# A macaron block (FFN, state-space mixer, FFN) on eight cores: loads as contiguous arrays in order of use, identity and gate rows sent once, a longer warm-up, and new instruction orders

**Profiler page.** One profiled execution on the slowest core, in us unless ns is written; L12 is line 12 of the kernel. 1 busy time (PEld: TensorE's weight loads), 2 busy tenths in 40 slices (PEclk: granted clock), 3 DMA queues, 4 the chain that ended last, 5 costly groups with the idle time before them and its releaser, 6 DMA issues. The chain is left out here.

```text
span 109.9 us, 2153 instructions; the slowest of 8 cores (107.9 to 109.9 us)
## 1 busy us (share of the span) xinstructions
PE 98.1 (89%) x753; PEld 89.0 (81%) x753; DVE 83.6 (76%) x203; ACT 63.5 (58%) x125; POOL 41.1 (37%) x52
## 2 busy tenths in 40 slices
PE   6708999999947999979996999999999999999990
PEld 4407999998936999968895778998996899999990
DVE  0424959989969279998999899999999756836451
ACT  4006799968533495187698634959887700284600
POOL 5100240486087004059699045258704552000000
PEclk9999999999997699999999999999999999999999
DMA  2899999400000000000000000000000000000202
GB/s 83 81 226 327 281 396 289 174 0 0 3 0 0 0 9 0 0 0 0 6 0 0 0 0 3 0 6 0 3 0 0 6 0 0 0 0 6 95 0 95
DMA packets 2894, 5.74 MB, mean 52 GB/s; under 512 B 450, under 2 KB 1602, under 8 KB 2756
## 3 DMA queue, kind: packets, MB, share of 16 engines
q1 hardware_dynamic: 2884, 5.61, 17.8%
HBM read 5.08 MB, written 0.52 MB: 51 GB/s over the span
## 5 line engine op out<-in xcount | busy, mean ns | idle before, releaser
L260 PE MATMUL bank<-xt_hi,wa_hi 128*128 128x256 f32 x64 | 18.6, 309 | 0.0
L260 PE MATMUL bank<-wb_hi,hid_hi 128*128 128x256 f32 x64 | 18.4, 288 | 0.0
L260 PE MATMUL bank<-wb_lo,hid_hi 128*128 128x256 f32 x64 | 17.9, 280 | 0.0
L260 PE MATMUL bank<-wb_hi,hid_lo 128*128 128x256 f32 x64 | 17.9, 279 | 0.0
L472 ACT ACTIVATE hidf<-bank,prm 128x256 f32<-128x256 f32 x32 | 13.4, 472 | 7.5 <-PE bank L260 6.1
L260 PE MATMUL bank<-xt_hi,wa_lo 128*128 128x256 f32 x64 | 17.7, 297 | 0.0
L589 DVE SCALAR_TENSOR_TENSOR acc<-bank,prm,acc 128x255 f32<-128x255 f32 (+5 forms) x30 | 13.7, 470 | 2.5 <-ACT acc L573 2.4
L485 DVE TENSOR_TENSOR hid_lo<-hidf,hid_hi 128x512 fp32r<-128x512 f32 x14 | 11.4, 820 | 5.3 <-ACT hid_hi L479 5.3
L260 PEld LDWEIGHTS bank<-xt_hi,wa_hi 128*128 128x128 f32 x64 | 13.4, 209 | 0.4 <-issue 0.4
L260 PE MATMUL bank<-xt_lo,wa_hi 128*128 128x256 f32 x64 | 13.6, 296 | 0.0
L260 PEld LDWEIGHTS bank<-xt_hi,wa_lo 128*128 128x128 f32 x64 | 13.3, 208 | 0.0
(11 more groups left out here) (127 smaller groups left out, 230.9 us busy)
## 6 DMA issues: line engine op xcount, KB each, us to landing
stage_io<-in_win SPq DMA_DIRECT2D x1, 1152.0 KB, 11.7
stage_ab<-in_wa SPq DMA_DIRECT2D x4, 256.0 KB, 6.4
stage_ab<-in_wb SPq DMA_DIRECT2D x2, 512.0 KB, 8.1
X<-in_x SPq DMA_DIRECT2D x4, 128.0 KB, 4.4
stage_io<-in_wout SPq DMA_DIRECT2D x1, 512.0 KB, 12.9
out<-X SPq DMA_DIRECT2D x4, 128.0 KB, 1.9
cst<-in_cst SPq DMA_DIRECT2D x1, 384.5 KB, 12.3
wgr<-in_wg SPq DMA_DIRECT2D x1, 256.0 KB, 6.6
```

Source lines behind the costliest of these rows:

```text
L260: ins = pe.matmul(dst, lhs(a, k), rhs(b, k), start=begin and n == 0, stop=end and n == len(passes) - 1)
```

**Starting point.**

| quantity | before |
|---|---|
| time, median of 3 runs | 111.75 us (111.47 to 112.49) |
| the profiled execution's own time | 111.67 us |
| its span on the slowest core | 109.9 us |
| busy TensorE, VectorE, ScalarE, GpSimd | 98.1, 83.6, 63.5, 41.1 us |
| TensorE busy from 60 to 100 us | 39.86 of 40 us, 339 matmuls |
| VectorE busy from 38.5 to 80 us | 39.48 of 41.5 us |
| read from HBM | 5.08 MB |

**Reference program.**

```python
x = x + 0.5 * ffn(layernorm(x))        # x: (16, 256, 256) float32
x = x + mixer(layernorm(x))
x = x + 0.5 * ffn(layernorm(x))

def ffn(x):                             # two experts, hard choice per token
    top = argmax(softmax(x @ Wg.T))
    out0 = gelu(x @ W0a.T + b0a) @ W0b.T + b0b
    out1 = relu(x @ W1a.T + b1a) @ W1b.T + b1b
    return where(top == 0, out0, out1)

def mixer(x):                           # d_inner 512, 8 heads of 64, state 16
    gate, xBC, dt = split(x @ W_in)
    xBC = silu(causal_conv4(xBC) + conv_b)
    xs, B, C = split(xBC)
    dt = softplus(dt + dt_bias)
    h_t = h_{t-1} * exp(-dt * exp(A_log)) + (dt * x_t) B_t;  y_t = h_t C_t
    y = (y + D_skip * xs) * silu(gate)
    return (y * rsqrt(mean(y * y) + eps) * norm_w) @ W_out
```

**Change tried.** Each load becomes an array of its own in DRAM, laid out as it is read; W_in arrives in three loads with a semaphore each, where it was one. The identity is sent once (128 columns, where a block of 512 was sent) and ScalarE copies it four times side by side. The difference of the gate's two rows is made on one partition by VectorE and spread over the partitions by a TensorE product against a row of ones; before, both rows came in 128 copies and GpSimd subtracted them. The identity is loaded ahead of the first weights. The warm-up matmuls go from 17 and 6 to 27 and 13, and ScalarE's first activation, with its table load, moves to the head of its list. The PSUM fills and the lists of the four engines come in a new order.

```diff
-K_TRI = K_ID + 4 * P
+K_TRI = K_ID + P
...
+WI_LOADS = (2, 3, 4)
...
-        ident, ident4 = cst[:, K_ID:K_ID + P], cst[:, K_ID:K_ID + 4 * P]
+        ident, ident4 = cst[:, K_ID:K_ID + P], sb("ident4", 4 * P)[:, :]
...
-        wgr = sb("wgr", NEXP * D)
-        gprod = [wgr[:, D:2 * D], sb("gprod", D)[:, :]]
-        ones = sb("ones", 1)
+        wg_row, wgr = sb("gprod", NEXP * D), sb("wgr", D)
+        gprod = [wg_row[:, t * D:(t + 1) * D] for t in range(TPS)]
+        ones, ones_row = sb("ones", 1), sb("ones_row", P)
...
-        def pool_gate(g):
-
-            g.wait_ge(s_wg, 16)
-            g.tensor_tensor(wgr[:, 0:D], wgr[:, 0:D], wgr[:, D:2 * D], ALU.subtract).then_inc(gate_set, 1)
+        def dve_gate_row(v):
+
+            v.wait_ge(s_wg, 16)
+            v.tensor_tensor(wg_row[0:1, 0:D], wg_row[0:1, 0:D], wg_row[0:1, D:2 * D], ALU.subtract).then_inc(gate_row_set, 1)
+
+        def pe_gate_rows(pe):
+
+            dst, done = fill(pe, "WG")
+            pe.wait_ge(ones_set, 4)
+            pe.wait_ge(gate_row_set, 1)
+            pe.matmul(dst[:, 0:D], ones_row[0:1, :], wg_row[0:1, 0:D], start=True, stop=True).then_inc(done, 1)
+
+        def act_gate_rows(a):
+            src, done = filled(a, "WG")
+            a.activation(wgr[:, :], src[:, 0:D], ACT.Copy).then_inc(done, 1)
+
+        def act_ident4(a):
+
+            a.wait_ge(s_id, 16)
+            a.activation(ident4.rearrange("p (h n) -> p h n", h=4), ident.unsqueeze(1).broadcast_to([P, 4, P]),
+                         ACT.Copy).then_inc(ident4_set, 1)
...
         @block.sync
         def _(sp):
+            sp_x(sp, 0)
+            sp_x(sp, 1)
+            sp_identity(sp)
+            sp_wa(sp, 0)
+            sp_params(sp)
+            sp_wa(sp, 1)
+            sp_x(sp, 2)
+            sp_x(sp, 3)
+            sp_wa(sp, 2)
+            sp_wa(sp, 3)
+            sp_gate(sp)
+            sp_bias(sp)
+            sp_wb(sp, 0)
+            sp_wb(sp, 1)
+            sp_wi(sp, 0)
+            sp_consts(sp)
+            sp_wi(sp, 1)
+            sp_wi(sp, 2)
+            sp_wo(sp)
...
         @block.tensor
         def _(pe):
-            for n in range(0, 17):
+            for n in range(0, 27):
                 pe_warm(pe, n)
             pe_turn(pe, 0)
-            for n in range(17, 23):
+            for n in range(27, 40):
                 pe_warm(pe, n)
             pe_first(pe, 0, 0)
             pe_first(pe, 0, 1)
+            pe_turn(pe, 1)
+            pe_gate_rows(pe)
             pe_first(pe, 0, 2)
-            pe_turn(pe, 1)
             pe_first(pe, 0, 3)
-            pe_first(pe, 1, 0)
             pe_first(pe, 1, 1)
             pe_second(pe, 0, 0, 0)
+            pe_second(pe, 0, 0, 1)
+            pe_first(pe, 1, 0)
             pe_second(pe, 0, 1, 0)
-            pe_second(pe, 0, 0, 1)
...
             pe_first(pe, 1, 2)
-            pe_second(pe, 1, 0, 0)
+            pe_first(pe, 1, 3)
             pe_second(pe, 1, 1, 0)
             pe_turn(pe, 2)
-            pe_first(pe, 1, 3)
+            pe_second(pe, 1, 0, 0)
+            pe_second(pe, 1, 1, 1)
             pe_bcdt(pe, 0)
             pe_pair(pe, 0, 'X', 0)
             pe_dt(pe, 0)
-            pe_second(pe, 1, 1, 1)
...
         @block.scalar
         def _(a):
+            act_warm(a)
+            act_ident4(a)
+            act_xt_hi(a, 0)
             act_wa_hi(a, 0)
-            act_xt_hi(a, 0)
             act_wa_hi(a, 1)
-            act_warm(a)
+            act_hidden(a, 0, 0)
             act_wa_hi(a, 2)
-            act_hidden(a, 0, 0)
             act_wa_hi(a, 3)
             act_hidden_hi(a, 0, 0)
+            act_gate_rows(a)
+            act_xt_hi(a, 1)
...
             act_wi_hi(a, 2)
+            act_wi_hi(a, 3)
+            act_clip(a)
+            act_hidden(a, 1, 2)
             act_hidden_hi(a, 1, 1)
-            act_hidden(a, 1, 2)
-            act_wi_hi(a, 3)
+            act_wi_hi(a, 4)
             act_hidden_hi(a, 1, 2)
             act_xt_hi(a, 2)
-            act_clip(a)
...
             dve_normed(v, 0)
+            dve_xt_lo(v, 0)
             dve_wa_lo(v, 0)
-            dve_xt_lo(v, 0)
             dve_stats(v, 1, 0)
+            dve_wa_lo(v, 1)
             dve_stats(v, 1, 1)
-            dve_wa_lo(v, 1)
             dve_moments(v, 1)
+            dve_veps(v, 1)
+            dve_normed(v, 1)
+            dve_gate_row(v)
+            dve_wa_lo(v, 2)
+            hidden_lo(v, 0, 0)
+            dve_wa_lo(v, 3)
+            dve_xt_lo(v, 1)
...
             dve_veps(v, 2)
+            dve_masks(v, 1)
             dve_normed(v, 2)
             hidden_lo(v, 1, 1)
-            dve_masks(v, 1)
             dve_xt_lo(v, 2)
...
             pool_rstd(g, 0)
             pool_rstd(g, 1)
-            pool_gate(g)
             wb_lo(g, 2)
             wb_lo(g, 3)
             pool_wi_lo(g, 0)
             pool_wi_lo(g, 1)
+            pool_wi_lo(g, 2)
             pool_rstd(g, 2)
             hidden_lo(g, 1, 2)
-            pool_wi_lo(g, 2)
             pool_wi_lo(g, 3)
             hidden_lo(g, 1, 3)
             pool_rstd(g, 3)
+            pool_wi_lo(g, 4)
             pool_shift(g, 3)
             pool_wo_scale(g)
-            pool_wi_lo(g, 4)
...
```

More of the change, by code:

```diff
@@ L305, in wb_lo, with wi_load @@
                               ALU.subtract).then_inc(wb_lo_done[n // 2], 1)
+        def wi_load(n):
+            return next(k for k, last in enumerate(WI_LOADS) if n <= last)
         def act_wi_hi(a, n):
-            a.wait_ge(s_wi, 16)
+            a.wait_ge(s_wi[wi_load(n)], 16)
             cols = WI_PARTS[n]
@@ L938, in macaron, with sp_x, sp_identity, sp_params @@
         block = ctx.enter_context(nc.Block())
[L940 to L949, removed]
-            sp.dma_start(prm[:, :], params).then_inc(s_prm, 16)
[L951 to L955, removed]
+        xv = x.rearrange("(n p) d -> n p d", p=P)
+        ov = out.rearrange("(n p) d -> n p d", p=P)
+        def sp_x(sp, n):
+            sp.dma_start(X[:, n, :], xv[n]).then_inc(s_x[n], 16)
+        def sp_identity(sp):
+            sp.dma_start(cst[:, 0:P], ident_in).then_inc(s_id, 16)
+        def sp_params(sp):
+            sp.dma_start(prm[:, :], params).then_inc(s_prm, 16)
+        def sp_wa(sp, p):
+            cols = slice(p * n_wa // NPAIR, (p + 1) * n_wa // NPAIR)
+            sp.dma_start(st_wa[:, cols], wa[p]).then_inc(s_wa[p], 16)
+        def sp_gate(sp):
+            sp.dma_start(wg_row[0:1, :], wg).then_inc(s_wg, 16)
+        def sp_bias(sp):
             sp.wait_ge(bias_cleared, 1)
@@ L958, in _, with sp_wb, sp_wi, sp_consts @@
                 sp.dma_start(bo[at:at + 1, :], bout).then_inc(s_bo, 16)
[L959 to L963, removed]
+        def sp_wb(sp, e):
+            cols = slice(e * n_wb // NEXP, (e + 1) * n_wb // NEXP)
+            sp.dma_start(st_wb[:, cols], wb[e]).then_inc(s_wb[e], 16)
+        def sp_wi(sp, n):
+            first = WI_PARTS[WI_LOADS[n - 1] + 1].start if n else 0
+            sp.dma_start(st_wi[:, first:WI_PARTS[WI_LOADS[n]].stop], win[n]).then_inc(s_wi[n], 16)
+        def sp_consts(sp):
+            sp.dma_start(cst[:, P:K_END], consts).then_inc(s_cst, 16)
+        def sp_wo(sp):
             sp.dma_start(st_wo, wout).then_inc(s_wo, 16)
-            for n in range(NTILE):
-                combined(sp, NSEQ + n // TPS, n % TPS)
-                sp.dma_start(ov[n], X[:, n, :]).then_inc(s_out, 16)
+        def sp_store(sp, n):
+            combined(sp, NSEQ + n // TPS, n % TPS)
+            sp.dma_start(ov[n], X[:, n, :]).then_inc(s_out, 16)
+        def sp_stored(sp):
             sp.wait_ge(s_out, 16 * NTILE)
+        @block.sync
+        def _(sp):
+            sp_x(sp, 0)
[17 more added lines that the diff above has]
+            sp_wo(sp)
+            sp_store(sp, 0)
+            sp_store(sp, 1)
+            sp_store(sp, 2)
+            sp_store(sp, 3)
+            sp_stored(sp)
         @block.tensor
         def _(pe):
-            for n in range(0, 17):
+            for n in range(0, 27):
                 pe_warm(pe, n)
             pe_turn(pe, 0)
-            for n in range(17, 23):
+            for n in range(27, 40):
                 pe_warm(pe, n)
@@ L1006, in _ @@
             pe_second(pe, 1, 1, 3)
+            pe_pair(pe, 0, 'X', 1)
             pe_pair(pe, 0, 'G', 0)
-            pe_decay(pe, 0, 0, 0)
+            pe_decay(pe, 0, 1, 0)
             pe_decay(pe, 0, 1, 1)
             pe_decay(pe, 0, 0, 1)
+            pe_decay(pe, 0, 0, 0)
+            pe_sums(pe, 0)
             pe_bc(pe, 0)
             pe_turn(pe, 3)
-            pe_decay(pe, 0, 1, 0)
-            pe_sums(pe, 0)
+            pe_pair(pe, 0, 'G', 1)
             pe_bcdt(pe, 1)
+            pe_px(pe, 0, 0)
             pe_pair(pe, 1, 'X', 0)
-            pe_dt(pe, 1)
-            pe_px(pe, 0, 0)
-            pe_pair(pe, 0, 'G', 1)
             pe_pair(pe, 1, 'X', 1)
             pe_px(pe, 0, 1)
+            pe_dt(pe, 1)
+            pe_cpt(pe, 0)
+            pe_state(pe, 0)
```

(82 more changed lines are left out.)

158 lines of the change are left out of this document (69 added, 89 removed), and 27 rows, old and new, of the table PSUM_FILLS.

**Forecast.** TensorE and VectorE were taken as nearly always busy later on, so time could be won only where they wait: 111.75 - 0.8 (start) - 1.7 (middle), about 109.2 us, 8 times in 10 from 106.8 to 112.2.

**After the run.** Change in run time: -3.3%.

The changed kernel takes 108.25 us (median of 4 runs, 108.03 to 108.58), 3.7 us less than the kernel before beside it (111.91 us). The ratio is 0.967, with a 95% interval from 0.962 to 0.973.

The account below looks back on a forecast made before the run.

Parts of the forecast that it names:

- a start shorter by 0.8 us: Up to the first products: earlier identity 0.7 us and longer warm-up perhaps 1 us, mostly lost again behind VectorE; 0.8 us counted.
- a middle shorter by 1.7 us: Around 31 to 38 us, the second layer's normalization and the slow matmuls behind it: 1.7 us counted on of 3.0 us.
- Its 339 matmuls between 60 and 100 us: TensorE busy 39.86 of 40 us there, 339 matmuls at 0.12 us each, so no time to win in that stretch.
- The contiguous arrays were to give nothing: DRAM loads: contiguous layout gives no visible gain, since loads past the first weights are not waited for.
- The identity ahead of the weights: At the start: products of 10.7 us can begin near 10.0 us, once the weights are split; 0.7 us.
- The longer warm-up: First 15 matmuls, 0.19 us each against 0.12 us: more warm-up may spare part of that, perhaps 1 us.
- The fear that the gate product and the second transposes would eat this up: At the start these and the third block of products stand behind VectorE; in the slower case TensorE is held up 1.5 us.
- the normalization might run alone: Second layer's normalization on VectorE: 2.75 us beside a GpSimd split, 0.73 us alone; ScalarE making the split's input later may part them.
- twelve were new, as the forecast counted: In the middle: new lists put twelve matmuls, about 1.4 us, ahead of the transpose that waits for the normalization.
- The price that the forecast put on the slow clock, 1.4 us: In the middle: 27 matmuls in 4.72 us at a granted clock of 0.69, 1.4 us more than at 0.12 us each.
- VectorE has no slack: In the mixer: VectorE busy 39.48 of 41.5 us up to 80 us, no gain; in the slower case new order costs 1 us.

**Why the prediction was right, and where its steps were wrong.**

The forecast was 109.2 us, from a start shorter by 0.8 us and a middle shorter by 1.7 us. The kernel took 108.25 us, 3.7 us less than before. The direction and the range held; the sum was made of the wrong terms, and that it came within 1 us is in part luck. On the slowest cores 1.3 us are won up to the transposes for the mixer, 0.5 us from there to the mixer's first products, and 1.7 us from those to its first scan products, where the forecast had 0.8 us for the start, 1.7 us for the middle and nothing for the mixer. (Its 339 matmuls between 60 and 100 us are 331 in the table by stretch, which leaves its 0.12 us each as it is.)

The main cause of the gain is two parts of the change, about equally large. Contiguous DRAM arrays bring 1.8%: put alone into the old kernel they gave 0.982 of its time, and the new kernel without them stood at 0.984 where it otherwise stands at 0.967. The new order of calls in the mixer brings about 1.6% within the new kernel, which stood at 0.983 with the old order there. Without both it stood at 0.993, so 2.5 of the 3.3% go with the two.

1. The contiguous arrays were to give nothing, since loads past the first weights are not waited for. This step failed, and it is one of the two large ones. It spoke of the loads past the first weights, judged them by whether their landing ended a wait on the core shown, and gave the layout no effect on the first weights, which are waited for. The layout set when they land: a 256 KB block of weights landed 5.4 us after issue as an array of its own and 6.4 us as a slice of a larger one, and from 5.5 to 8.25 us the DMA engines moved 267 GB/s with contiguous arrays and 125 GB/s with slices, on the slowest cores of the new kernel with either (221 to 267 and 66 to 212 GB/s over the eight cores). The late weights cost twice on the slowest core with slices: TensorE was idle for 2.59 us, and then ran the next products at 0.21 us each instead of 0.12, at a granted clock of 0.51. The Trainium skill (DMA: Bandwidth & Descriptors, section "Latency and other measured facts") advises padding the row pitch or laying tiles out contiguously, for row pitches that are large powers of two, from 512 KiB up and so far above the 8 KB of these slices; the runs here agree with the advice, and none shows the page's own figures.

2. The identity ahead of the weights was to bring the first products forward by 0.7 us. Its place brings nothing that can be measured: with the identity behind the weights again, but contiguous, the kernel took 108.37 us, and its ratio to the old kernel was the same 0.967. The first products did start 1.30 us earlier on the slowest core (10.69 and 9.39 us). The arrays' layout accounts for most of that: with slices in the new kernel they start at 10.50 us on its slowest core.

3. The longer warm-up was to spare perhaps 1 us. That fits but is not settled: the new kernel with the old warm-up took 0.9 us more (ratio 0.976, from two runs, with an interval from 0.964 to 0.987). In its trace six cores run the first 24 products slowly (4.4 to 5.3 us to the second transposes, against 3.0 us on all cores with the long warm-up). The fear that the gate product and the second transposes would eat this up did not come true: TensorE began the third block of products at 13.61 us, when the old kernel had just begun its second.

4. In the middle the normalization might run alone, and 1.7 of 3.0 us were to come back. The mechanism was named rightly and the change was wrongly expected to remove it. The normalization still began 0.07 us after a GpSimd split and took 2.65 us. Of the products ahead of the transposes twelve were new, as the forecast counted, but seven were taken away, which it did not count. TensorE still waited 0.88 and 0.80 us there, and 0.99 us ahead of the twelve, and on the slowest core ran on at a granted clock of 0.69, a mixture of its two levels, 1.2 and 2.4 GHz. The price that the forecast put on the slow clock, 1.4 us, was good: in one execution of the new kernel three cores had it and took 17.0 to 17.1 us to the next transposes, the five others 15.7 us. With one wait more, which holds GpSimd back until the normalization is done, the latter took 0.74 us, the clock stayed at 1.00 in this stretch on all cores and the kernel took 106.05 us (ratio 0.945). So the 2.2 us of this term were there to be had, and the change did not take them. The Trainium skill (SBUF — State Buffer, section "Who interferes with whom") says that VectorE and GpSimd share one pair of ports, which one of them holds for a whole instruction while the other is blocked; the trace agrees, 0.74 us alone against 2.65 us.

5. In the mixer VectorE has no slack, so nothing was to be won there. A busy share near 1 was taken for work that cannot shrink. Part of it was blocking, and the order decided what TensorE had to wait for: with the old order steps of the other sequence's softplus stood ahead of the matrix that TensorE needs next, and one of them, on 128x16 elements, took 1.28 us beside GpSimd, against 0.16 us elsewhere. The new order puts the matrix 0.9 us behind its scans instead of 2.8 us, and TensorE's wait of 0.85 us for it is gone. From the mixer's first products to the first scan products the slowest core won 1.7 us.

What stays open: put alone into the old kernel the mixer's new order gave 0.997 (0.992 to 1.001). That kernel has a wait of its own, 1.2 us longer, where the old front and the new mixer meet in one PSUM bank, so this run shows neither that the order is worth nothing there nor that it is worth 1.6%. How the remaining 0.7% (0.2 to 1.3) divide between warm-up, front order and the 0.45 MB no longer sent was not separated; putting the old front order back took 0.9 us, but in a kernel with the same kind of extra wait. Which cores meet GpSimd's split in the normalization, and which lose the clock behind it, changes from core to core, and no run shows what decides the latter.

**What to carry to other kernels.**

Where all cores load the same weights at the start, give every transfer a contiguous array of its own in DRAM and compare the landing times of all cores, not of one, since the slowest core sets the time. Do not read an engine's busy share as its work; look for short operations that take many times their usual duration, and see what the neighbour on the shared path was doing. Two engines that block each other can be parted by one wait or by the order of calls; here one wait was worth 2.2 us.

**What the runs showed of the hardware.**

- While the first weights came in slices, rows of 2 KB that lie 8 KB apart, one core's DMA engines moved 125 GB/s at a busy share of 0.82 (226 GB/s at 0.94 on the slowest core of the kernel before); with contiguous blocks of the same size it was 267 GB/s at 0.96. Over the eight cores of the new kernel it was 66 to 212 GB/s at a busy share of 0.65 to 0.96 with slices, and 221 to 267 GB/s at 0.78 or more without. The busy share hardly tells the two apart.
- VectorE's normalization took 0.74 us alone and 2.65 us beside GpSimd; a 128x16 operation took 0.16 and 1.28 us. GpSimd's two operations beside the normalization took 1.27 and 1.35 us.
- A core that was slower at first ended earlier. In the kernel before, one core ran up to 30 us at a granted clock of 0.89; GpSimd's split came later there, the normalization took 0.74 us, and the core's span was 107.9 us, where the others took 109.5 to 109.9.
- In the kernel before, the record shows a granted clock of 1.00 from 10.7 to 13.6 us, while the matmuls took about 0.2 us each, about twice as long as later. In that stretch the pace of the matmuls, and not the record, tells the level; in the new kernel with slices the record does show it (0.51 from 10.5 to 13.8 us, at 0.21 us a matmul).
- In one execution of the new kernel all eight cores made the same three waits around the mixer's transposes; three of them then ran at a granted clock of 0.69 from 33 to 38.5 us, and five at 1.00.
